# Attention layer with 16 small heads: score matmuls of two head halves on two row tiles of the array, with single-bank rings and unrolled steps

### Which function is being tuned?

```python
# x: (4, 512, 128) fp32; 16 heads of 8
q = (x @ wq.T + bq).reshape(b, h, t, d)      # a plain reshape: head h is made of 32 tokens
k = (x @ wk.T + bk).reshape(b, h, t, d)
v = (x @ wv.T + bv).reshape(b, h, t, d)
q, k = (rope(q), rope(k))                    # one angle for all positions
scores = jnp.einsum('bhqd,bhkd->bhqk', q, k) / np.float32(np.sqrt(d))
p = jax.nn.softmax(scores, axis=-1)
o = jnp.einsum('bhqk,bhkd->bhqd', p, v)
o = o.transpose(0, 2, 1, 3).reshape(b, t, m) @ wo.T + bo
x = layernorm(x + o)
# ffn: the gate always picks expert 1
x = layernorm(x + relu(x @ W1[1] + b1[1]) @ W2[1] + b2[1])
```

### Which lines change?

The scores of heads 0 to 7 use partitions 0 to 47 (with the rows of the maxima, 0 to 50), those of heads 8 to 15 partitions 64 to 111 (114). A group is now two heads of each half, and the program deals them out so that neighbouring score matmuls, of either kind, stand on different halves. Scores and transposed scores each have a ring of three single banks; maxima and exponentials go 512 columns at a time. Value matmuls come in whole key tiles of 512 columns. All loops are written out, and the projections of batches 2 and 3 stand among the first scores, which used to follow all projections. GpSimd, not ScalarE, copies the keys of the next batch into the slots, along with the queries. The cut diff:

```diff
-J = H // G
-N = B * G
+NG = B * G
 TERMS = 6
-KP = TERMS * DK
-KM = 96
-KS = KM - 3
-K0 = 64
-MROWS = 24
+KS = TERMS * DK
+KP = KS + 3
+U1 = 64
+HALF = T // 2
+SC = 8 * NG
+OFF = 16
 EPS = 1e-5
+ONES = float(np.array([0x3F803F80], np.uint32).view(np.float32)[0])
...
-        st_ps = ps("st_ps", [128, 2, 2, T])
-        s_ps = ps("s_ps", [128, 2, T])
+        s_ps = ps("s_ps", [128, 3, T])
+        st_ps = ps("st_ps", [128, 3, T])
...
-        def slot_and_source(slot, p0, q, bi, j0=0, j1=J):
-
-            return (slot[0:KP, q, j0:j1].rearrange("p j (c r) -> p j c r", c=C),
-                    qk_all[p0:p0 + KP, bi, :, 128 * q + R * j0:128 * q + R * j1].rearrange("p c (j r) -> p j c r", r=R))
-
+        N_SMALL, N_BIAS = 4, 2
+
+
+        def y_step(o):
+            return 16 * o + (20 if o % 2 else 24)
+
+        A_STEP, P_STEP, X_STEP, H0_STEP, H1_STEP, F_STEP = 41, 45, 53, 59, 62, 65
+
+        def slot_copy(slot, whole, q, b):
+
+            return (slot[0:U1 + KP, q].rearrange("x p (c r) -> x p c r", c=C),
+                    whole[0:U1 + KP, b % 2, :, 64 * q:64 * q + 64].rearrange("x c (p r) -> x p c r", r=R))
+
+        def score_tile(n):
+
+            g, m = divmod(n, 16)
+            return g, m // 8, m // 2 % 4, m % 2
+
+        def st_tile(n):
+
+            g, m = divmod(n, 16)
+            return g, m // 4, m // 2 % 2, 1 - m % 2
...
-            def read_back(b, n0=0):
-
-                sp.wait_ge(q_out[b], Q_OUT)
-                sp.dma_start(qk_all[0:KP, b, :, n0:T],
-                             q_dram[b].rearrange("(c d) t n -> (d t) c n", d=DK)[:, :, n0:T]).then_inc(qk_in[b], 16)
-                sp.wait_ge(k_out[b], K_OUT)
-                sp.dma_start(qk_all[K0:K0 + KP, b, :, n0:T],
-                             k_dram[b].rearrange("(c d) t n -> (d t) c n", d=DK)[:, :, n0:T]).then_inc(qk_in[b], 16)
-
-            def read_first():
-
-                for out, slots, dram, p0 in ((q_out, Q_OUT, q_dram, 0), (k_out, K_OUT, k_dram, K0)):
-                    sp.wait_ge(out[0], slots)
-                    sp.dma_start(qk_all[p0:p0 + KP, 0, :, 0:128],
-                                 dram[0].rearrange("(c d) t n -> (d t) c n", d=DK)[:, :, 0:128]).then_inc(qk_first, 16)
+            def read_back(b, n0, n1, done):
+
+                for landed, slots, whole, dram in ((q_out, Q_OUT, q_all, q_dram), (k_out, K_OUT, k_all, k_dram)):
+                    sp.wait_ge(landed[b], slots)
+                    for u in range(2):
+                        sp.dma_start(whole[U1 * u:U1 * u + KS, b % 2, :, n0:n1],
+                                     dram[b].rearrange("(c d) t n -> (d t) c n", d=DK)[:, :, HALF * u + n0:HALF * u + n1])\
+                          .then_inc(done, 16)
...
+            def rows_to_slot(g):
+                b, q = divmod(g, G)
+                sp.wait_ge(rows_ready, g + 1)
+                for u in range(2):
+                    sp.dma_start(m_dram[q, u].rearrange("k c r -> c k r"), m_rows[:, q, u]).then_inc(rows_out[q], 16)
+                sp.wait_ge(rows_out[q], 32 * (b + 1))
+                for u in range(2):
+                    sp.dma_start(q_slot[U1 * u + KS:U1 * u + KP, q].rearrange("k p n -> k (p n)"),
+                                 m_dram[q, u, 0:24].rearrange("(k m) c r -> k (m c r)", k=3)).then_inc(rows_in[q], 16)
...
+            def refill(g):
+
+                b, q = divmod(g + G, G)
+                pool.wait_ge(qk_in[b], 64)
+                pool.wait_ge(st_ready, 16 * g + 16)
+                pool.tensor_copy(*slot_copy(k_slot, k_all, q, b))
+                pool.tensor_copy(*slot_copy(q_slot, q_all, q, b)).then_inc(qk_refilled, 1)
...
-            def group(g, q, b, first, last):
-                for s in range(8):
-                    kt, p = divmod(s, 2)
-                    act.wait_ge(st_ready, 8 * g + s + 1)
-                    if not (first and q == 0):
-                        act.wait_ge(pv_done, 4 * g + kt - 3)
-                    act.activation(probs[:, kt, 2 * p:2 * p + 2], st_ps[:, p], ACT.Exp).then_inc(exp_done, 1)
-                    if s in (1, 3, 5, 6) and not (first and q == 0) and not (last and q):
-                        if first and q == 1 and s == 1:
-                            act.wait_ge(qk_in[1], 32)
-
-                        j = (s + 1) // 2 - (s < 6)
-                        ins = act.copy(*slot_and_source(k_slot, K0, (q - 1) % G, b + 1 if q else b, j, j + 1))
-                        if j == J - 1:
-                            ins.then_inc(k_refilled, 1)
...
+            def exponent(n):
+                g, kt, p, u = st_tile(n)
+                act.wait_ge(st_ready, n + 1)
+                if g:
+                    act.wait_ge(pv_done, 4 * (g - 1) + kt + 1)
+                act.activation(probs[:, kt, 2 * p + u], st_ps[:, n % 3], ACT.Exp).then_inc(exp_done, 1)
...
+            def maximum(n):
+                g, p, qt, u = score_tile(n)
+                i = 4 * p + qt
+                dve.wait_ge(scores_ready, n + 1)
+                dve.tensor_reduce(neg_max[:, g % G, u, i:i + 1], s_ps[:, n % 3], AX.X, ALU.max, negate=True)\
                    .then_inc(max_done, 1)
...
+            def score(n):
+                g, p, qt, u = score_tile(n)
+                q = g % G
+                if n >= 3:
+                    pe.wait_ge(max_done, n - 2)
+                pe.matmul(s_ps[:, n % 3], q_slot[U1 * u:U1 * u + KS, q, p, 128 * qt:128 * qt + 128],
+                          k_slot[U1 * u:U1 * u + KS, q, p], start=True, stop=True).then_inc(scores_ready, 1)
+
+            def score_t(n):
+                g, kt, p, u = st_tile(n)
+                q = g % G
+                if n >= 3:
+                    pe.wait_ge(exp_done, n - 2)
+                pe.matmul(st_ps[:, n % 3], k_slot[U1 * u:U1 * u + KP, q, p, 128 * kt:128 * kt + 128],
+                          q_slot[U1 * u:U1 * u + KP, q, p], start=True, stop=True).then_inc(st_ready, 1)
+
+            def values(w):
+                g, kt = divmod(w, 4)
+                q, opens, closes = g % G, w % 8 == 0, w % 8 == 7
+                pe.wait_ge(exp_done, 4 * w + 4)
+                if kt == 0 and g >= G:
+                    pe.wait_ge(v_refilled, g - G + 1)
+                if opens and w:
+                    pe.wait_ge(o_copied, w // 8)
+                for j in range(4):
+                    ins = pe.matmul(o_ps[32 * j:32 * j + 32], v_slot[:, q, j, kt], probs[:, kt, j], start=opens, stop=closes)
+                ins.then_inc(pv_done, 1)
...
+            for k in range(SC + OFF + 2):
+                e = k - OFF
+                if e == 0:
+                    pe.wait_ge(v_nat_ok, B)
+                    pe.wait_ge(qf_ok, 2 * B)
+                    pe.wait_ge(kf_ok, 2 * B)
+                    pe.wait_ge(wT_ok, 4)
+                    pe.wait_ge(v_zero, 2 + G)
+                    pe.wait_ge(ld_ffn, 64)
+                if k < SC and k % 8 == 0:
+                    g = k // 8
+                    if g == 0:
+                        pe.wait_ge(slot_0, 1)
+                        pe.wait_ge(g_ok, 1)
+                    elif g < G:
+                        pe.wait_ge(slots_first, g)
+                    else:
+                        pe.wait_ge(qk_refilled, g - G + 1)
+                if 0 <= e < SC and e % 8 == 0:
+                    pe.wait_ge(rows_in[e // 8 % G], 32 * (e // 32 + 1))
+                for i in range(2):
+                    if k < SC:
+                        score(2 * k + i)
+                    if 0 <= e < SC:
+                        score_t(2 * e + i)
+                if e >= 3 and e % 2:
+                    values((e - 3) // 2)
+                late_projections(k)
+                small_stages(e)
```

More of the change, by code:

```diff
@@ L89, in build_layer @@
         bq_g = sb("bq_g", [128, 1])
-        one = sb("one", [1, 1])
+        one = sb("one", [1, 128])
+        bv_row = sb("bv_row", [1, D])
+        bv_rows = sb("bv_rows", [1, TILES, D])
         ident = sb("ident", [128, 128])
-        bv_perm = sb("bv_perm", [128, D])
+        qf = sb("qf", [128, 2, T])
+        kf = sb("kf", [128, 2, T])
+        rest_d = sb("rest_d", [128, T])
+        rest_p = sb("rest_p", [128, T])
         q_parts = sb("q_parts", [128, B, 3, T], BF16)
@@ L296, in store @@
-            def store(b, bi):
-                sp.wait_ge(ln_done, 2 * b + 2)
[L298 to L308, removed]
@@ new lines, in _ @@
+            for m in range(2):
+                sp.dma_start(b1_sb[:, m:m + 1], b1[E_SEL, 128 * m:128 * m + 128].rearrange("(p o) -> p o", o=1)).then_inc(ld_ffn, 16)
+            write_k(1)
+            write_q(1)
+            sp.wait_ge(all_fill_1, 2)
+            read_back(1, 0, HALF, qk_in[1])
+            write_v(1)
+            read_v(1)
+            for g in range(NG):
+                rows_to_slot(g)
+                if g in (0, 1):
+                    write_k(g + 2)
+                    write_q(g + 2)
+                    write_v(g + 2)
+                    read_v(g + 2)
+                if g == 2:
```

(268 more changed lines are left out.)

438 lines of the change are left out of this document (134 added, 304 removed).

### What did one profiled run look like?

The page is one execution under the profiler, slowest core; times in us unless marked ns, Lnnn a source line. Parts: engine busy times, 40 slices in busy tenths (PEclk is TensorE's granted clock), DMA queues, the critical chain, the costliest instruction groups (busy, mean ns, idle before and its releaser), DMA issues.

```text
span 302.6 us, 5216 instructions
## 1 busy us (share of the span) xinstructions
PE 262.8 (87%) x1654; PEld 94.2 (31%) x1654; DVE 210.9 (70%) x385; ACT 196.5 (65%) x237; POOL 102.9 (34%) x198
## 2 busy tenths in 40 slices
PE   3983887949989998999899989989998999998490
PEld 2650111212223323423343234323432332342350
DVE  6898997734877887797659877967697886120414
ACT  3691932624887888777777786877587767867130
POOL 8777145140040330417050804350526106004111
PEclk9996555885999999999999999999999999999757
DMA  5689949969695000000000100000001000001001
GB/s 134 200 218 211 321 137 157 203 172 147 90 145 64 3 0 5 1 5 3 4 3 4 36 2 3 0 3 0 3 0 39 2 3 2 3 1 37 0 0 35
DMA packets 35271, 18.14 MB, mean 60 GB/s; under 512 B 15444, under 2 KB 35156, under 8 KB 35252
## 3 DMA queue, kind: packets, MB, share of 16 engines
q1 hardware_dynamic: 34820, 17.71, 29.0%
q10 hardware_dynamic: 432, 0.20, 0.2%
HBM read 9.31 MB, written 8.59 MB: 59 GB/s over the span
## 4 chain that ended last, share of the span: by engine, by line
PE 69%; DVE 15%; issue 7%; ACT 3%; DMA 1%; SPq 1%; POOL 1%; POOLq 0%; DVEq 0%; ACTq 0%
PE o_ps L849 22%; PE s_ps L826 18%; PE st_ps L835 17%; DVE neg_max L737 5%; DVE neg_max L641 2%; ACT y_raw L549 2%; PE mi_ps L892 2%; PE mi_ps L898 2%; PE mi_ps L866 2%; DMA bias_bc<-in_L_ffn_b 1%; DVE q_parts L621 1%; PE s_ps L988 1%; PE mi_ps L878 1%; DVE probs L619 1%; DVE bv_perm L610 1%
## 5 line engine op out<-in xcount | busy, mean ns | idle before, releaser
L523 ACT ACTIVATE probs<-st_ps 128x1024 f32<-128x1024 f32 x128 | 131.0, 1024 | 70.2 <-PE st_ps L835 68.7
L641 DVE TENSOR_REDUCE neg_max<-s_ps 128x1 f32<-128x512 f32 x224 | 147.3, 684 | 34.0 <-PE s_ps L826 33.2
L826 PE MATMUL s_ps<-k_slot,q_slot 93*128 93x512 bf16 x224 | 88.9, 400 | 8.7 <-issue 4.4
L849 PE MATMUL o_ps<-probs,v_slot 128*32 128x256 f32 (+1 forms) x896 | 79.9, 430 | 4.2 <-ACT y_raw L549 4.1
L835 PE MATMUL st_ps<-q_slot,k_slot 96*128 96x512 bf16 x256 | 79.8, 395 | 0.0
L826 PEld LDWEIGHTS s_ps<-k_slot,q_slot 93*128 93x128 bf16 x224 | 21.8, 97 | 74.3 <-DVE neg_max L641 51.5
L385 POOL CAST m_src<-neg_max 128x16 bf16<-128x16 f32 x16 | 3.1, 196 | 88.9 <-DVE neg_max L641 81.8
L849 PEld LDWEIGHTS o_ps<-probs,v_slot 128*32 128x32 f32 x896 | 17.9, 109 | 49.5 <-issue 40.9
L835 PEld LDWEIGHTS st_ps<-q_slot,k_slot 96*128 96x128 bf16 x256 | 25.0, 101 | 21.0 <-issue 7.9
L529 ACT COPY k_slot<-qk_all 48x512 bf16 (+1 forms) x48 | 28.9, 603 | 0.0
L399 POOL COPY q_slot<-qk_all 48x512 bf16 (+1 forms) x48 | 27.2, 606 | 0.8 <-issue 0.7
(11 more groups left out here) (109 smaller groups left out, 226.1 us busy)
## 6 DMA issues: line engine op xcount, KB each, us to landing
qk_all<-q_dram SPq DMA_DIRECT2D x3, 768.0 KB, 8.2
qk_all<-k_dram SPq DMA_DIRECT2D x3, 768.0 KB, 13.1
q_dram<-q_parts SPq DMA_DIRECT2D x4, 384.0 KB, 4.4
k_dram<-k_parts SPq DMA_DIRECT2D x4, 384.0 KB, 3.3
q_dram<-q_parts SPq DMA_DIRECT2D x12, 128.0 KB, 3.1
x_nat<-in_L_attn_x SPq DMA_DIRECT2D x4, 256.0 KB, 4.0
k_dram<-k_parts SPq DMA_DIRECT2D x4, 256.0 KB, 3.0
v_dram<-v_nat SPq DMA_DIRECT2D x4, 256.0 KB, 4.3
```

The lines of the kernel that those rows point to most:

```text
L523: act.activation(probs[:, kt, 2 * p:2 * p + 2], st_ps[:, p], ACT.Exp).then_inc(exp_done, 1)
L641: dve.tensor_reduce(neg_max[:, q, m // 8, m % 8:m % 8 + 1], s_ps[:, m % 2], AX.X, ALU.max, negate=True)\
L826: pe.matmul(s_ps[:, m % 2], q_slot[0:KS, q, j, 128 * qt:128 * qt + 128], k_slot[0:KS, q, j], start=True, stop=True).then_inc(scores_ready, 1)
L849: ins = pe.matmul(o_ps[32 * j:32 * j + 32, n0:n1], v_slot[:, q, j, kt], probs[:, kt, j, n0:n1], start=opens, stop=closes)
```

### How fast was the old version?

| | |
|---|---|
| median of 3 runs | 304.62 us |
| profiled execution, span | 302.6 us |
| TensorE matmuls busy | 262.8 us (87%) x1654 |
| VectorE busy | 210.9 us (70%) x385 |
| ScalarE busy | 196.5 us (65%) x237 |
| GpSimd busy | 102.9 us (34%) x198 |
| chain that ended last, by engine | PE 69%; DVE 15%; issue 7%; ACT 3% |
| mean granted TensorE clock | 0.908 |

### Faster or slower?

The changed kernel takes 291.43 us (median of 4 runs, 290.19 to 293.28); beside it the kernel before took 303.69 us. The ratio is 0.96, with a 95% interval of 0.9549 to 0.9651: 12 us less, about half of the 25 us that were forecast. The forecast range, 267 to 296 us, holds it. Medians here are over all launches of a kernel; ratios leave out the slower ones, those more than 1.5% above its fastest.

What follows compares the result with a forecast made beforehand. TensorE bounds the kernel before, VectorE after, at about 50.5 us per batch. Two middle batches save 8 us each, the last 6, the first half batch perhaps 3: 304.6 - 25 = 280 us, range 267 to 296.

Steps and rivals of the forecast that it cites:

- The steady stretch: Per batch: TensorE work falls from 56.3 to 43 us, the period from 58.4 to about 50.5 us.
- the overlap: Neighbouring score matmuls on rows 0 and 64 run together, taking about 13 us per batch off TensorE.
- The 13 us of TensorE work: Saving per batch on 128 score matmuls of about 0.213 us, 27 us in all, if they overlap.
- VectorE as the bound: Per batch VectorE keeps 64 maxima of 0.684 us and its norms, 46 to 48 us, and becomes the bound.
- The 3 to 4 us added for waits: Per batch, cost to VectorE of three close engines, TensorE in order and fp32 work between scores.
- ScalarE: Per batch: split exponentials of an estimated 0.6 us each, 38 us; 43 us with other copies, key refill moved to GpSimd.
- The start: Before the first scores: fewer projections ahead, but smaller reads and single-bank maxima, so no gain.
- a saving of 3 us after them: First half batch, then holding a low clock and 4.4 us of "issue", gives back perhaps 3 us.
- The beat: Waits per half key tile before the change: 1.54 us, value matmuls 0.57, four score matmuls the rest, about 0.85.
- The end: After the last values: the 25 us there stay.
- The feared low clock: Waiting TensorE gets clock 0.63, or row tiles don't overlap: 56 us per batch, 309 us; slower by over 1%: 0.07.

### Why the prediction named the right direction and half the size

The main cause of the measured 12 us (303.7 to 291.4) is a steady stretch that became 23 us shorter, less 9 us more at the start and 2 at the end. In the steady stretch a batch takes 50.0 us instead of 58.4. At the start TensorE stands still for 15.5 and 8 us, because the rows of maxima, which the transposed scores need, stand behind other transfers in the program of SyncE, the engine that issues them. With the order of SyncE's transfers alone changed, so that these rows go first, the kernel takes 267.5 us, 0.884 of the time before.

- **The steady stretch: right in size.** Forecast were 43 us of TensorE work and 50.5 us per batch; measured are 43.3 and 50.0. The score matmuls of two row tiles start at the same time to 0.01 us; with all of them on rows 0 to 50 they start 0.23 us apart. The Trainium skill, "TensorE: Matmul & The Clock Gate", Part 3, says that small matmuls on different tiles of the array run concurrently; the trace agrees. The Trainium skill, the same page, section "Why this matters for your kernels", says that a matmul of 32 rows alone takes as long as one of 128; for 48 and 51 rows the trace agrees, with 0.38 to 0.39 us for one of them as for one of 93 rows.
- **Why it is shorter: only partly as argued.** The prediction gave the gain to the overlap. With score matmuls over all rows and no overlap the batch still takes 53.8 us. So about 4.6 of the 8.4 us come with the rest of the change, and the overlap adds 3.8; with all score matmuls on rows 0 to 50 a batch takes 54.8 us, which makes it 3.6 and 4.8. Both are single runs. The 13 us of TensorE work that the prediction credited to the overlap came out right by luck: the overlap takes 9.5 to 10.6 us away, and 3.4 to 2.3 go with the rest. A part of that is seen in the traces: value matmuls over half a key tile took 0.57 us, over a whole one 0.99 us, an estimated 2 us less per batch. The rest (single banks in rings of three, exponentials in pieces, the key copies off ScalarE) wasn't taken apart by runs. The third bank is needed for the gain: with the overlap but two banks a batch takes 58.2 us, and the kernel 328.8 us, 1.065 of the time before. Two banks without the overlap weren't run. As a whole the kernel without the overlap took 300.4 us in its one run, 9 us more than with it: what the rest of the change gains in the batches is mostly spent on the stops at the start.
- **VectorE as the bound: true by a small margin.** VectorE is busy 44.3 of 50.0 us and TensorE 43.3, each waiting for the other in turn. With 16.5 us of VectorE's work taken away (maxima over half the columns) the batch only falls to 46.7 us, and the kernel to 284.1. The 3 to 4 us added for waits between the three engines were the right kind of term, but the period of 50.5 us was met because two errors cancel: forecast were 46 to 48 us of VectorE work, norms included, and 3 to 4 us of waits, measured are 44.3 and 5.7. The Trainium skill, "TensorEngine Tiling (Array Packing)", section PSUM Bottleneck, warns that packing speeds up TensorE and not the reading out of PSUM; the trace agrees, with 9.5 us of TensorE work taken away by the overlap and 3.8 us of time.
- **ScalarE: over-estimated.** 43 us per batch were expected, 37.5 are measured. The mean exponential of 512 columns is 0.604 us, as estimated, but five in a row take 2.58 us, 0.52 each. The 64 of a batch take 34.4 us, not 38, and the other copies 3.1 us, not 5.
- **The start: the step that failed.** The prediction had no gain before the first scores and a saving of 3 us after them. Measured is the first copy of the summed values 9.4 us later. The scores did start earlier (23.0 us against 27.0), and the maxima of group 0 were ready at 40.4 us, as before the change. But their rows went out at 58.4 us, because the new order of SyncE's program puts the reading back of batch 1 ahead of them, with a wait of 8 us for its v. The whole diff shows this order, the cut one doesn't; the prediction read SyncE's part for the amount of work only, not for what waits behind what. With the rows of group 0 ahead of the reading back of batch 1, and the traffic of batch 3 put off, the kernel takes 280.2 us; with the rows ahead of the traffic of batches 2 and 3 as well it takes 267.5 us. The 4.4 us of "issue" at 62 us in the trace before was the same wait, small: the rows of group 1 were ready at 51.5 us and issued at 61.5, behind the reading back of v of batch 1 and the writing of batch 3, and TensorE went on at 66.7 us. It could have been read as a warning.
- **The beat: a small slip.** The prediction takes 0.57 us from the 1.54 us of half a key tile and calls the rest about 0.85 us; it is 0.97, of which four score matmuls are 0.85. The forecast uses only the 0.85.
- **The end: 2.4 us missed.** The feed-forward matmuls of the third batch now come after the last value matmuls (at 265.0 us in the chain), and its norm after them, before the last batch's own.
- **The feared low clock** doesn't come in the steady stretch; it is 1.00 there. It comes around the stops: 0.50 from 46 us through the first stop to 72 us, and from 93 to 102 us after the second.

### What carries over to other kernels?

When engines are within a few microseconds of each other, forecast the new period from the longest one plus a few microseconds of waits, and look at the number of banks between them as hard as at the matmuls: the third bank was worth 8.2 us a batch here. An overlap of matmuls is worth what the other engines leave of it: here 3.8 us of time for 9.5 us of TensorE work. Read the queue of transfers as a program in order: for every small transfer that an engine will wait for, look at which waits and which large transfers stand ahead of it. A short "issue" gap in the profile before may be such a wait, and a change that reorders transfers can make it longer: from 4.4 to 15.5 us here.

### What did the runs show of the hardware?

TensorE's granted clock stayed at 0.50 from 35 to about 175 us in the kernel whose score matmuls all stood on rows 0 to 50 (346.5 us), though TensorE was busy for 50.0 of 50.0 us from 110 to 160 us. With the same order of work on 112 and 115 rows the clock was 1.00 from 100 us on (300.4 us). In the kernel with one row tile it rose at about 175 us, while four fp32 transposes of the full array ran; four of the same kind at 125 us and at 159 us had not raised it. Each is one run, and the few rows in use can't be the only way to a low clock while TensorE works: in the kernel with both row tiles that takes 267.5 us, it was 0.50 from 30 to 63 us with TensorE busy for 32.1 of the 33 us, in a launch of it that took 274.7 us. So the cause stays open.

The mean time of one instruction in the profile overstates the pace of a row of them: maxima of 0.679 us come four in 2.48 us, exponentials of 0.604 us five in 2.58 us.
